# A second attention with relative positions handled by head group, and three layer normalisations handled batch by batch

**Trace summary.** How to read it: one execution, slowest core, us unless ns; L and a number is a source line. 1 busy time by engine, 2 the same in 40 slices (tenths; PEclk the granted TensorE clock), 3 DMA queues, 4 the chain that set the end, 5 groups by cost and what they waited for, 6 DMA issues and landing times.

```text
span 935.5 us, 14835 instructions
## 1 busy us (share of the span) xinstructions
PE 797.7 (85%) x6274; PEld 594.7 (64%) x6274; DVE 634.5 (68%) x519; ACT 487.0 (52%) x653; POOL 478.0 (51%) x256
## 2 busy tenths in 40 slices
PE   5889999999999999999999999868785132839878
PEld 2556777777777777777777777646665132727557
DVE  5048888788887887887887888895330009384895
ACT  4348557567476476475575675643321038523261
POOL 0026876876877867867868768595310111112200
PEclk9979999999999999999999999988887666959999
DMA  7110110110110110100101101011489850001001
GB/s 269 42 45 4 43 46 2 46 47 1 46 46 2 46 46 1 46 23 24 47 1 46 46 1 46 1 46 47 189 229 261 189 142 1 21 26 46 1 1 46
DMA packets 30353, 52.71 MB, mean 56 GB/s; under 512 B 2384, under 2 KB 25296, under 8 KB 26576
## 3 DMA queue, kind: packets, MB, share of 16 engines
q1 hardware_dynamic: 30288, 51.77, 18.3%
HBM read 41.87 MB, written 9.90 MB: 55 GB/s over the span
## 4 chain that ended last, share of the span: by engine, by line
PE 72%; DVE 9%; ACT 6%; SPq 4%; DMA 4%; issue 3%; POOL 1%; ACTq 0%; DVEq 0%
PE ps L299 22%; PE ps L307 21%; PE ps L352 13%; PE ps L370 6%; SPq L190 4%; DMA rel_scratch<-blocks 3%; PE ps L315 3%; PE ps L381 1%; PE ps L290 1%; ACT s_buf L749 1%; PE ps L502 1%; ACT v_buf L627 1%; DVE blocks L1087 1%; DVE s_buf L1186 1%; DVE rmax L1184 1%
## 5 line engine op out<-in xcount | busy, mean ns | idle before, releaser
L870 POOL TENSOR_TENSOR s_buf<-s_buf,r_all 128x1024 f32<-128x1024 f32 x94 | 198.7, 2151 | 2.9 <-DVE r_all L1025 2.9
L635 ACT COPY s_buf<-ps 128x1024 f32<-128x1024 f32 x128 | 129.7, 1013 | 68.3 <-PE ps L352 68.3
L352 PE MATMUL ps<-q_blk,k_t 64*128 64x256 f32 x1024 | 147.7, 408 | 6.7 <-ACT s_buf L635 6.7
L983 DVE TENSOR_REDUCE extra<-s_buf 128x128 f32<-128x2048 f32 x48 | 109.4, 2280 | 42.3 <-ACT s_buf L635 42.3
L644 ACT ACTIVATE s_buf<-s_buf 128x1024 f32<-128x1024 f32 x128 | 135.7, 1063 | 4.6 <-DVE s_buf L1005 4.5
L352 PEld LDWEIGHTS ps<-q_blk,k_t 64*128 64x128 f32 x1024 | 89.3, 188 | 54.8 <-issue 38.6
L619 ACT ACTIVATE k_t<-ps,cols 128x512 f32<-128x512 f32 x64 | 44.0, 688 | 129.6 <-PE ps L299 129.6
L1005 DVE TENSOR_TENSOR s_buf<-s_buf,ps 128x2048 f32<-128x2048 f32 x48 | 106.9, 2283 | 0.5
L1012 DVE TENSOR_REDUCE ps<-s_buf 128x128 f32<-128x4096 f32 x16 | 70.8, 4428 | 45.3 <-ACT s_buf L644 45.3
L848 POOL TENSOR_TENSOR odd_lo<-raw,odd_hi 128x512 fp32r<-128x512 f32 x32 | 41.3, 1290 | 113.8 <-ACT odd_hi L612 113.8
L842 POOL TENSOR_TENSOR v_buf<-v_buf,extra 128x512 f32<-128x512 f32 x64 | 82.7, 1295 | 14.6 <-ACT v_buf L627 14.6
(11 more groups left out here) (178 smaller groups left out, 1384.2 us busy)
## 6 DMA issues: line engine op xcount, KB each, us to landing
raw<-in_ctxT SPq DMA_DIRECT2D x16, 1024.0 KB, 4.8
s_buf<-rel_scratch SPq DMA_DIRECT2D x64, 128.0 KB, 4.0
rel_scratch<-blocks SPq DMA_DIRECT2D x10, 810.0 KB, 7.7
raw<-in_Wk SPq DMA_DIRECT2D x2, 1024.0 KB, 5.4
raw<-in_Wq SPq DMA_DIRECT2D x2, 1024.0 KB, 6.1
raw<-in_Wv SPq DMA_DIRECT2D x2, 1024.0 KB, 4.9
extra<-in_EvRel SPq DMA_DIRECT2D x1, 2048.0 KB, 9.5
x_res<-in_x SPq DMA_DIRECT2D x1, 1024.0 KB, 5.5
```

Source lines behind the costliest of these rows:

```text
L352: last = mm(ps[:, 2 + half_rows, i * 2 * P:(i + 1) * 2 * P], k_t[rows, hg, b * P:(b + 1) * P], q_blk[rows, b * C + hg, :], start=True, sto ...
L635: copy(piece(t, p).rearrange("p e (u n) -> p (e u) n", u=2), ps[:, 2:4, :]).then_inc(s["s_evac"], 1)
L870: pool.tensor_tensor(part, part, spread(r_all, 4), ALU.mult).then_inc(s["attn_pool"], 1)
L983: nc.vector.tensor_reduce(m_ps if k == 0 else m_next[:, k % 2, :], over_pairs(t, 2 * k, 2), AX.XY, ALU.max).then_inc(s["max_done"], 1)
```

**Timings so far.**

| | before |
|---|---|
| time, median of 3 runs | 936.7 us (935.32 to 937.66) |
| time of the profiled execution | 937.31 us |
| span of the profiled execution | 935.5 us, mean granted clock 0.933 |
| PE busy | 797.7 us (85%) |
| DVE busy | 634.5 us (68%) |
| ACT busy | 487.0 us (52%) |
| POOL busy | 478.0 us (51%) |
| memory traffic | 41.87 MB read, 9.90 MB written |
| chain that ended last, by engine | PE 72%, DVE 9%, ACT 6%, SPq 4%, DMA 4%, issue 3% |

**Task.**

```python
x = x + cross_attention(layernorm(x), ctx)          # softmax over heads and batches
# second attention, on y = layernorm(x)
q, k, v = proj(Wq), proj(Wk), proj(Wv)              # (4, 16, 128, 32)
rel = clip(r[:, None] - r[None, :], -64, 64) + 64   # (128, 128)
a_q, a_k, a_v = Eq[rel], Ek[rel], Ev[rel]
content = einsum('bhld,bhmd->bhlm', q, k)
rel_k = einsum('bhld,lmd->bhlm', q, a_k)
rel_q = einsum('bhmd,lmd->bhlm', k, a_q)
pos_pos = einsum('lmd,lmd->lm', a_q, a_k)
attn = softmax((content + rel_k + rel_q + pos_pos) * scale, axis=-1)
out = einsum('bhlm,bhmd->bhld', attn, v) + einsum('bhlm,lmd->bhld', attn, a_v)
x = x + out
x = x + gated_attention(layernorm(x))               # third block
```

**Patch.** The rows come in groups of 32 instead of 8, and the windows have 159 columns. The scratch tensor is laid out flat, with a pitch such that one transfer with an address step of a row's pitch less one element reads a whole head group with all its shifts. There are 16 stores and 8 reads, and the stores of one head group are issued around the reads of the group before. Query and key projections are cut in halves that stand between the window products. Logits, softmax, transposes and the value projection go by head group. The logits are added from PSUM to the `k`-side windows in place; a subtraction and one exponential serve each group, with the sum taken on VectorE. The value table (`EvRel`) is loaded after the third group's logits.

The layer normalisations take mean, root and normalisation of one batch at a time, and transposes, copies and low parts follow by batch. The output projection of the first attention reads `odd_hi` and `odd_lo`. In the first attention, value projections stand in other cycles, the output bias is added to `x_res` before the tiles, and VectorE scales five pieces of the last tile instead of four. The core of the diff:

```diff
-MB = P // LB
+LB = 32
+LG = P // LB
 WIN = P + LB - 1
-ROUNDS = [(3 * r, min(3 * r + 3, MB)) for r in range(6)]
-NROUND = len(ROUNDS)
-SLOTS = 5
+ROWS = J * WIN
+RUN = ROWS - LB + 1
+PITCH = ROWS + LB + 4
+GROUP = P * PITCH - LB
+NROUND = 4 * C
+SLOTS = 6
...
+        FREE = (13, 15, 30, 38, 128)
+        v_cycles = [n for n in range(8 * T + 5) if (n % 8 >= 4 or n >= 8 * T) and n not in FREE]
+        k_cycles = [n for n in range(8 * T) if n % 8 < 4]
+        cycles = sorted(k_cycles + v_cycles)
...
+        def v_at(n):
+            return divmod(v_cycles.index(n), B) if n in v_cycles else None
...
         def dve_pieces(t):
-            return 2 if t < T - 1 else 4
+            return 2 if t < T - 1 else 5
...
+        k_lb = v_buf[:, 0].rearrange("p b n -> p (b n)").rearrange("p (h l b) -> p h l b", h=C, b=B)
+        q_lb = k_t[:, :, :].rearrange("p h (l b) -> p h l b", b=B)
...
+        def staged(n):
+            base = n % SLOTS * 2 * ROWS
+            return ring[:, base:base + 2 * ROWS].rearrange("p (g j w) -> p g j w", g=2, j=J)
...
+        def rk_part(u):
+            return rows_of(flat[:, u * B * ROWS:(u + 1) * B * ROWS])
+
+        def rq_part(u):
+            slot = u % 3
+            if slot == 2:
+                return rows_of(extra[:, 0:B * ROWS])
+            return rows_of(flat[:, (C + slot) * B * ROWS:(C + slot + 1) * B * ROWS])
...
+        def lg(u):
+            return flat[:, u * B * ROWS:(u + 1) * B * ROWS].rearrange("p (n w) -> p n w", w=WIN)[:, :, 0:P]
...
+                kind = n // 2 % 2
+                sp.wait_ge(s["rk_evac" if kind else "rq_evac"], n // 4 * 2 + n % 2 + 1)
+                first = (n // 4 + kind * C) * LG * GROUP + 2 * (n % 2) * GROUP
+                dst = bass.AP(scratch.tensor, first, [[PITCH, P], [GROUP, 2], [1, ROWS]])
+                load(dst, staged(n).rearrange("p g j w -> p g (j w)"), f"rel_out_{n % SLOTS}")
+
+            def rel_load(kind, u):
+
+                for n in (4 * u + 2 * kind, 4 * u + 2 * kind + 1):
+                    sp.wait_ge(s[f"rel_out_{n % SLOTS}"], 16 * (n // SLOTS + 1))
+                first = (u + kind * C) * LG * GROUP + LB - 1
+                rows = bass.AP(scratch.tensor, first, [[B * PITCH - 1, P], [PITCH, B], [1, RUN]])
+                dst = rk_part(u) if kind else rq_part(u)
+                load(dst[:, :, 0:RUN], rows, f"rk_in_{u}" if kind else f"rq_in_{u}")
...
+            for n in range(4):
+                rel_store(n)
+            for u in range(C):
+                if u == 3:
+                    sp.wait_ge(s["lg_psum"], 1)
+                rel_load(0, u)
+                if u < C - 1:
+                    rel_store(4 * u + 4)
+                    rel_store(4 * u + 5)
+                rel_load(1, u)
+                if u < C - 1:
+                    rel_store(4 * u + 6)
+                    rel_store(4 * u + 7)
+            weight_load(4)
+            sp.wait_ge(s["lg_psum"], 3)
             load(ev_rel, a["EvRel"], "ev_in")
...
+            def transposes(y, k, b):
+
+                pe.wait_ge(s["ln_done"], B * k + b + 1)
                 for c in range(C):
-                    for b in range(B):
-                        if c == 0:
-                            pe.wait_ge(s["ln_done"], B * k + b + 1)
-                        last = nc.tensor.transpose(ps[:, banks + c, b * P:(b + 1) * P], y[:, b, c * P:(c + 1) * P], ident[:])
-                    last.then_inc(s["tr_done"], 1)
+                    last = nc.tensor.transpose(ps[:, 4 + b, c * P:(c + 1) * P], y[:, b, c * P:(c + 1) * P], ident[:])
+                last.then_inc(s["tr_done"], 1)
...
+            def proj_half(slot, bank, done, hg, k):
+
+                terms = [(u, v, c) for u, v in PARTS for c in range(C)]
+                for u, v, c in terms[6 * k:6 * k + 6]:
+                    last = mm(ps[:, bank, :], w_parts[v][:, slot, c, hg * P:(hg + 1) * P], x_parts[u][:, c, :],
+                              start=(u, v, c) == terms[0], stop=(u, v, c) == terms[-1], skip_group_check=True)
+                if k == 1:
+                    last.then_inc(done, 1)
...
-                if i >= 4 and 1 <= t <= T:
-                    project_v(t - 1, i - 4)
+                if v_at(n):
+                    project_v(*v_at(n))
...
-                out_proj(0, b, s["wo_psum"], b)
-
-
-            transposes(y_ln, 4, 1)
+                out_proj(0, b, s["wo_psum"], b, x_parts=ctx_parts[1])
+                if b >= 2:
+                    transposes(y_ln, 1, b - 2)
+            for b in range(2, B):
+                transposes(y_ln, 1, b)
...
+            def keys2(hg, k):
+                if k == 0 and hg > 0:
...
+                proj_half(1, 4, s["k2_psum"], hg, k)
...
+            def relative(n):
+
+                hg, kind, part = n // 4, n // 2 % 2, n % 2
+                rows_lb, table = (q_lb, 0) if kind else (k_lb, 1)
+                if n == 0:
+                    pe.wait_ge(s["x1_done"], B)
+                elif n % 4 in (1, 2):
+                    pe.wait_ge(s["rq_evac"], 2 * hg + n % 4)
+                else:
+                    pe.wait_ge(s["rk_evac"], 2 * ((n - 1) // 4) + (1 if n % 4 == 3 else 2))
+                if part == 0:
+                    pe.wait_ge(s["q2_evac" if kind else "kf_evac"], hg + 1)
+                for g in (2 * part, 2 * part + 1):
                     for j in range(J):
                         rows = slice(j * HD, (j + 1) * HD)
...
+                        group = rows_lb[rows, hg, g * LB:(g + 1) * LB, :].rearrange("p l b -> p (l b)")
+                        window = P - LB * (g + 1)
+                        last = mm(ps[:, j, g % 2 * WIN:(g % 2 + 1) * WIN], group, tab[rows, table, window:window + WIN],
+                                  start=True, stop=True, skip_group_check=True)
+                last.then_inc(s["rel_psum"], 1)
...
+            def logits(u):
+                pe.wait_ge(s[f"rq_in_{u}"], 16)
+                if u == 0:
...
+                else:
+                    pe.wait_ge(s["lg_done"], u)
                 for j in range(J):
                     for b in range(B):
...
+                        mm(ps[:, 4 + j, b * P:(b + 1) * P], heads(rq_part(u))[:, b, j, :], ident[:],
                            start=b == 0, stop=False, is_transpose=True, skip_group_check=True)
                 for b in range(B):
                     for j in range(J):
                         rows = slice(j * HD, (j + 1) * HD)
...
+                        last = mm(ps[:, 4 + j, b * P:(b + 1) * P], q_lb[rows, u, :, b], k_lb[rows, u, :, b],
+                                  start=False, stop=True, skip_group_check=True)
                 last.then_inc(s["lg_psum"], 1)
...
+            def attention_t(u):
+                base = 0 if u < 2 else 4
+                pe.wait_ge(s["exp2"], u + 1)
+                if u < 2:
+                    pe.wait_ge(s["v2_evac"], u + 1)
...
+                for b in range(B):
+                    for j in range(J):
+                        last = nc.tensor.transpose(ps[:, base + b, j * P:(j + 1) * P], lg_all[:, u, b, j, :], ident[:])
+                    last.then_inc(s["at_psum"], 1)
...
+            for k in range(2):
+                keys2(0, k)
+            for k in range(2):
+                queries2(0, k)
+            for hg in range(1, C):
+                for k in range(2):
+                    relative(4 * hg - 4 + k)
+                    keys2(hg, k)
+                for k in range(2):
+                    relative(4 * hg - 2 + k)
+                    queries2(hg, k)
+            relative(12)
+            logits(0)
+            for n in range(13, 16):
+                relative(n)
+            logits(1)
+            values2(0, 0)
+            logits(2)
+            attention_t(0)
+            logits(3)
+            values2(1, 0)
+            attention_t(1)
+            attention_t(2)
+            values2(2, 0)
+            values2(3, 1)
+            attention_t(3)
+
...
             for hg in range(C):
...
+                pe.wait_ge(s["at_done"], B * (hg + 1))
...
+            def ln_std(k, b):
+                act.wait_ge(s["mv_done"], B * k + b + 1)
+                nc.scalar.activation(rstd[:, b:b + 1], mean_var[:, b, 1:2], ACT.Sqrt, bias=eps).then_inc(s["std_done"], 1)
...
+            weight_hi(1)
...
+                act.wait_ge(s["av_done"], 8 * (T - 1) + 4 + b + 1)
+                copy(odd_hi[:, b, :], ps[:, 4 + b, :]).then_inc(s["x_hi_done"], 1)
...
+            for b in range(B):
+                ln_std(1, b)
+                if b >= 2:
+                    split_hi(1, b - 2)
             weight_hi(2)
-            for hg in range(C):
+            for b in range(B - 2, B):
+                split_hi(1, b)
+            def keys2(hg):
                 act.wait_ge(s["k2_psum"], hg + 1)
...
+                copy(by_row(k_lb[:, hg]), ps[:, 4, :].rearrange("p (b l) -> p b l", b=B)).then_inc(s["kf_evac"], 1)
...
+            def relative(n):
+                act.wait_ge(s["rel_psum"], n + 1)
...
```

(133 more changed lines are left out.)

330 lines of the change are left out of this document (94 added, 236 removed).

**Outcome.** Run time went down by 6.1%.

With the change the kernel takes 879.65 us (median of 4 runs, 877.81 to 881.4) against 937.12 us before on the same chip (4 runs): a ratio of 0.9391, 95% interval 0.9373 to 0.9409. The forecast was 884 us.

What follows compares the result with a forecast made beforehand. Transfers were taken to bound the second attention's stage: 8.5, 76, 6 and 14 us make about 104 instead of 148.5, gaining 44; with normalisations and first attention 53 us, hence 884 us, 8 times in 10 between 866 and 905.

Steps and rivals of the forecast that it cites:

- 9 us from the other stretches: Outside the second attention's stretch: layer normalisations about 3, 3 and 1 us, earlier value projections and fifth piece perhaps 2.
- Transfers set the end, in one pipeline: Second attention, first key projection to table product: stays bound by transfers, about 104 us instead of 148.5, gaining 44 us.
- The rate: Second attention's stores, reads and one weight: 21.4 MB at the old stores' 282 GB/s, 76 us.
- 6 more for waits: Second attention's transfer pipeline: 6 us added for waits on landed stores.
- the slow old reads: Position terms' old reads: 202 GB/s in 512-byte pieces; new pieces of about 2.4 KB should reach 282 GB/s.
- What follows the last read: Second attention, up to table product: four vector passes, an exponential and copies, 14 us; first three groups' work hidden behind transfers.
- Before the first store: Second attention's start: half of 12.80 us of projections plus about 2 us of products and eviction, 8.5 us.
- The layer normalisations: Batchwise, a quarter of 4.41 us of transposes stays behind the last batch: about 3 us each at first two, 1 at third.
- The rest of the first attention: First attention: earlier value projections and the fifth piece on VectorE give perhaps 2 us.

Runs made afterwards that it cites:

- the fastest kernel: Changed kernel plus two TensorE moves, extra transposes at the first two normalisations, square root's table loaded earlier, third normalisation over all batches again: 871.85 us, ratio 0.9294.

**Why the prediction was right, and where its sum was not.**

**The outcome.** The kernel went from 937.12 to 879.65 us, where 884 was forecast, because the position terms of the second attention no longer make two trips to memory one after the other, and because logits and softmax go by head group beside the transfers instead of after them. From its first key projection to the product with the value table the chain takes 90.5 us instead of 148.5. That stretch gave 58.0 us, and the span shrank by 57.5; the rest of the kernel gave nothing in sum. Up to the landing of the last read that is waited for the way fell from 98.9 to 66.6 us, behind it from 49.6 to 23.9. The forecast had 90.5 and 14 us for these two, so a gain of 8 and of 36 where 32 and 26 were measured, and 9 us from the other stretches. Its total is right by luck: it had too little from the transfers and too much from the work behind them and from the rest. No run put the softmax back to all heads at once, so the 26 us are read from the two chains and not taken apart by a run.

**Transfers set the end, in one pipeline: right.** The forecast expected a stage bound by transfers. With the change the transfer engines are full from 676 to 716 us, at a share of 1.01 to 1.04. With all stores put before the reads, bytes and pieces unchanged, the kernel took 895.28 us, so the overlap of stores and reads carries some 14 us of the gain.

**The rate: the term that was mis-sized.** The forecast took 282 GB/s, the rate of the old stores, for 21.4 MB, which gave 76 us and 6 more for waits. The stores began at 666.0 us and the last read that the chain waits for had landed at 722.2: 56 us instead of 82, at a mean of 349 GB/s and up to 397. At 349 GB/s the 21.4 MB would take 61 us, waits included. Another 5 us are bytes that the chain did not wait for, as 19.6 MB had moved by then: the weight had landed earlier, and the very last read was not waited for. The 282 GB/s was no limit: it was the mean of a stretch in which the engines moved 360 GB/s for 12 us and 32 GB/s for the last 3.

The forecast also put the slow old reads down to pieces of 512 bytes against 2.4 KB. With the new reads cut into 512-byte pieces the kernel still took 881.3 us, as fewer bytes make up for the rate; with the reads made narrow, every eighth partition in eight times as many transfers, it took 892.73 us. By themselves, whole reads over 128 partitions moved 404 GB/s, narrow ones 219, and reads in 512-byte pieces 293. The old reads were narrow and short and moved 202, but the queue issued them at just that pace, 131 KB every 0.65 us, while their landing time stayed at 4 us. So the issue of many small transfers is a rival for the old rate that no run takes apart; for the narrow reads it is not, as the queue issued 240 GB/s and their landing time grew from 2.9 to 8.4 us.

The Trainium skill (SBUF — State Buffer, "Door 1: The DMA port swizzle") says that "DMA bandwidth depends on how many of the 16 SBUF ports your partitions reach", and picks a port by bits 2 to 4 and 6 of the partition's number. By that rule every eighth partition reaches 8 of the 16 ports. The traces fit it: 219 of 404 GB/s is 0.54. That the ports are the cause is not shown, as no run had 16 partitions that reach more or fewer of them.

**What follows the last read: mis-sized the other way.** The forecast had 14 us of vector passes, an exponential and copies, and hid the logits and value projections behind the transfers. The stretch took 23.9 us with TensorE on its chain for all but 0.7 us: three of the four value projections (8.4 us) stand behind the last logits in program order, beside logits, transposes and the product with the values. With one of the three moved ahead of the last logits, and one projection of the first attention moved too, the kernel took 876.02 us, and the way from the second attention's first key projection to the table product was 88.6 us instead of 90.5; VectorE's passes then bound it.

**Before the first store: nearly right.** 10.4 us against 8.5, as half of the projections took 8.03 us instead of 6.4; their first 2.5 us ran at a granted clock of 0.50.

**The layer normalisations: wrong.** About 7 us were forecast; with all three put back the kernel took 879.2 us, so they gave nothing that these runs can tell. The parts differ. With only the third put back it took 874.86 us, a ratio to the kernel before of 0.9328 against 0.9391, so the third by batch costs about 6 us, and the first two together give about 4; part of the 4 is that with all three put back TensorE also waited for the low parts of a weight. The forecast counted the transposes that leave the chain and not what the projections behind them do. With the change the third query projection starts at a granted clock of 0.50 and takes 13.60 us; before it started at 1.00 and took 11.21. With extra transposes in the gaps it started at 1.00 and took 11.21 again, and the kernel took 876.47 us. At the first normalisation the gain was also small because the square root's table (1.28 us) is now loaded on the chain, after the input. With it loaded earlier, beside the other changes of the fastest kernel, the transposes began at 11.44 instead of 12.48 us.

That broken transposes cause the low clock is not shown. In the run with only the third normalisation put back, unbroken transposes were followed by 0.50 all the same, and with all three put back the first query projection took 16.33 us. What lets the clock rise stays open here, and each trace is of one execution, so how much a start differs from one execution to the next is not shown either. That it was 0.50 at the start of the second attention's projections and of the third queries, and costs 2.4 us at the third, is read from the rows; at the first queries it is read from the pace of the products alone.

**The rest of the first attention: worth a microsecond at most.** Two were forecast. With the old cycles put back the kernel took 881.73 us, not told apart from the change. One of the moved projections now stands before the last score; with that one put behind it the output projection started 2.1 us earlier.

**A gain that was not foreseen.** The table product fell from 10.7 to 8.0 us, as its 64 columns lie 636 instead of 512 bytes apart. In the run in which the same product took columns 512 bytes apart it took 11.5 us. The gain hides that the last part of the kernel lost more than the 2.0 us of the balance: 2.4 us at the third queries and 1.5 us at the third attention's first logits, where the granted clock was 0.77 over 819 to 826.5 us and 1.00 at the same place before.

**What to carry to other kernels.**

A rate read from a trace is that of one access pattern, so before a transfer is costed by it, one should see how wide it was, whether the engines were full for all of the stretch and whether the queue that issues paced it; a transfer engine that is full is not yet fast. When a chain of transfers is shortened, the program order of the engine behind it becomes the bound: here whatever TensorE still had to do after the last read that it waited for counted in full, and moving one projection ahead of it paid until VectorE's passes became the bound. When work is cut into batches so that it starts earlier, the granted clock of the product that follows has to be counted with it.

**What the runs showed of the hardware.**

- Reads that fill every eighth partition, in eight times as many transfers, move 219 GB/s where the same bytes over 128 partitions move 404, at a share of 1.04 in both.
- Transfers of 131 and of 155 KB over every eighth partition were issued one every 0.65 us from one queue, which is 202 and 240 GB/s.
- Pieces of 512 bytes instead of 2,420 cost 28% of the rate of wide transfers (293 against 404 GB/s).
- 256 products with 64 moving columns take 11.5 us when the columns lie 512 bytes apart and 8.0 us at 636 bytes, at a granted clock of 1.00. Why is open.
- The start of a projection differed between kernels with the same TensorE order ahead of it: 32 products of the first queries took 13.97 us in one and 16.33 us in another, both behind 16 unbroken transposes, with six and three products in the first 2.4 us.
